# Operand stacks of two attention loops built by DMA, bank and row copies moved to ScalarE, first loads split over two queues

## The chip, the cores and the metric

The kernel runs on the 8 cores of one Trainium2 chip. Core c works on batch element c alone and no data passes between cores. The time is device microseconds (us) of the slowest core. TensorE (PE in the profile) multiplies matrices into the eight banks of PSUM. VectorE (DVE), ScalarE (ACT) and GpSimd (POOL) do the rest, and SyncE (SP) issues the DMAs. Each engine works through its own instructions in program order and waits on semaphores.

## The reference

Four layers, each an attention part and a feed-forward part, both with a modulated layer norm (h = norm(x) * (1 + c) + s) and a gated residual. The change bears on the attention parts of layers 2 and 3:

```
# L2: 16 heads of 8 dimensions, causal
attn = jnp.einsum('bhqd,bhkd->bhqk', q, k) * scale
attn = jnp.where(causal[None, None], attn, -jnp.inf)
out  = jnp.einsum('bhqk,bhkd->bhqd', softmax(attn), v)
# L3: 8 heads of 16 dimensions, values of width 128
scores = jnp.einsum('bhsd,bhtd->bhst', q, k) / jnp.sqrt(dk)
att = jnp.einsum('bhst,bhtd->bhsd', softmax(scores), v)
out = att.reshape(S, B, D, H).sum(axis=-1).reshape(B, S, D)
```

In the kernel every core holds 512 positions (T) of one batch element, channels on the partitions, x as a 128 x 512 tile.

## The kernel before

All weights are loaded by DMAs that SP issues in one list (`loads`, L2239). Its first entries are the positions, the norm constants, x, the columns (with the bias row, under one semaphore) and the first modulation weights. The first layer norm (`ln_pe`, L390 and L394) needs x and the norm constants.

Both attention parts run through `att_pe`, `att_act`, `att_dve` and `att_pool`; a = 0, width 8 is layer 2 (called a2 below), a = 1, width 16 is layer 3 (a3). Queries and keys are each split into three bf16 parts. A **stack** is a 128 x 512 bf16 tile whose rows are six products of parts of a head's dimensions, and, in rows set apart, the (negated) row maximum, so that one bf16 matmul gives exact scores. a2 takes two heads to a stack (a pair, 8 pairs, 4 steps to a pair, 32 steps). a3 takes one head to a stack (two stacks to a pair, 4 pairs, 16 steps). Each stack for q and for k is built on TensorE: three matmuls of a choosing matrix with the three parts (L1292) into bank 6 (`X_BANK`), then ScalarE copies the bank out (L1385 for q, L1388 for k). In a2, each pair's q stack is built at the step before that pair starts (step number 4p of the pair before), its k stack three steps later. In a3 one stack is built in each of the steps 0 to 11.

Per step n, in TensorE's order: the next stack if one is due; the transposed scores of step n-7 (L1331), which ScalarE turns into exponentials (L1411; in a2 GpSimd cuts the diagonal block, L1440); the values product of step n-9, or n-10 in the second half (L1350, fp32), into bank 7; at n % 4 == 1 the transposes of the row maxima of the pair before (L1360); then the scores of step n for both halves (L1374), each of which waits until VectorE has taken the maximum out of that half's bank in the step before (L1483 in a2, L1486 in a3). After the transposes, ScalarE copies two rows from bank 6 into the q stack (L1418) and VectorE two rows for the second half (L1474). The transposed scores of a pair's first step need both.

Halfway, the values bank is emptied: VectorE copies two blocks of 32 rows to `oT` (L1459) and ScalarE takes the logarithm of two blocks of sums (L1395), and TensorE waits for both before the next values product.

Filler matmuls on zeros (L370, `warm()`) stand ahead of chosen waits, their numbers in the table `WARM`.

## Time and profile before

| | us |
|---|---|
| Median of 3 runs | 364.44 (362.06 to 365.5) |
| The profiled execution's own time | 363.05 |
| Its span, first to last instruction of the slowest core (core 7) | 361.3 |
| Spans of the 8 cores | 356.3 to 361.3 |
| TensorE, VectorE, ScalarE, GpSimd busy | 333.3, 213.0, 153.2, 33.8 |
| a2 loop, first stack to last values product | about 132.9 to 198.9 |
| a3 loop | about 260.6 to 309.8 |

Times in the rows are counted from the span's start. A timeline row gives start, duration, engine, line, operation, what it writes and reads with shapes, the count of merged instructions, and in square brackets the engine's idle time before it and what ended that. Matmul ends are modelled, so the distance between starts is the surer measure; an fp32 matmul shows as two records.

### The profile page before, as it was taken

To read this page: it belongs to the slowest core of one execution; us is meant where nothing else is said; L and a number is where in the kernel's file an instruction comes from. 1 tells how busy PE (TensorE), PEld (TensorE's weight loads), DVE (VectorE), ACT (ScalarE), POOL (GpSimd) and SP (SyncE) were. 2 spreads that over 40 slices of the span, in tenths; PEclk is the share of its full clock that TensorE was granted. 3 is DMA by queue.
4 is the path that set the end of the run, shared out by engine and by line. 5 is a ranking of instruction groups with operands and counts; after the bars stand their busy time and mean duration, and the time that the engine had idled before them with its cause. 6 is when DMAs were issued, how large, how long until landed. Compare 5 with 4: busy or idle time off the path is not lost.

```text
span 361.3 us, 6092 instructions; the slowest of 8 cores (356.3 to 361.3 us)
## 1 busy us (share of the span) xinstructions
PE 333.3 (92%) x2451; PEld 189.3 (52%) x2451; DVE 213.0 (59%) x559; ACT 153.2 (42%) x265; POOL 33.8 (9%) x74
## 2 busy tenths in 40 slices
PE   6999969999898999999798989999999999998996
PEld 3777658558673564233223644446644222677773
DVE  5644614477566668777773457753577572347763
ACT  2323231537444462665655425222735668230131
POOL 5000004000000024222213000000120000000000
PEclk9999988999999999999989999999999999999999
DMA  7999938200000000000000200000000000000000
GB/s 145 320 317 255 297 98 263 87 2 5 4 0 1 2 0 0 3 1 2 0 0 3 96 22 1 0 0 0 2 0 2 0 0 2 1 2 1 2 0 29
DMA packets 8046, 17.72 MB, mean 49 GB/s; under 512 B 3183, under 2 KB 5713, under 8 KB 7378
## 3 DMA queue, kind: packets, MB, share of 16 engines
q1 hardware_dynamic: 8018, 17.33, 16.1%
q8 instruction: 19, 0.31, 0.4%
q14 instruction: 9, 0.07, 0.1%
HBM read 17.07 MB, written 0.26 MB: 48 GB/s over the span
## 4 chain that ended last, share of the span: by engine, by line
PE 69%; DVE 18%; ACT 6%; issue 4%; DMA 1%; SPq 0%; DVEq 0%; ACTq 0%
PE banks L1350 8%; PE banks L370 7%; PE banks L1292 6%; PE banks L1374 4%; PE banks L1331 3%; PE banks L390 3%; DVE banks L1483 3%; PE banks L394 2%; PE banks L1567 2%; PE banks L1568 2%; PE banks L566 2%; DVE tiles L1474 1%; DMA X<-in_x 1%; ACT rstd L407 1%; PE banks L582 1%
## 5 line engine op out<-in xcount | busy, mean ns | idle before, releaser
L370 PE MATMUL banks<-zerosb_wide,zerosb 128*128 128x256 bf16 x512 | 69.1, 280 | 1.3 <-POOL zerosb_wide L2269 1.3
L370 PEld LDWEIGHTS banks<-zerosb_wide,zerosb 128*128 128x128 bf16 x512 | 50.2, 102 | 18.3 <-issue 7.0
L1411 ACT ACTIVATE wide<-banks 128x1024 f32<-128x1024 f32 (+3 forms) x48 | 38.2, 809 | 9.0 <-PE banks L1331 8.7
L1350 PE MATMUL banks<-wide 128*64 128x512 f32 (+3 forms) x192 | 40.6, 512 | 0.5 <-ACT rstd L1395 0.5
L1483 DVE CUSTOM_DVE_ANT_0 banks<-banks,const 128x128 f32<-128x128 f32 (+3 forms) x64 | 30.7, 511 | 10.9 <-PE banks L1374 10.3
L1374 PE MATMUL banks<-tiles 128*128 128x512 bf16 (+4 forms) x96 | 24.7, 334 | 3.7 <-DVE small L1483 3.0
L1292 PE MATMUL banks<-tiles,f 128*128 128x512 bf16 x96 | 26.2, 389 | 1.1 <-DVE tiles L1474 0.4
L1486 DVE TENSOR_REDUCE small<-banks 128x1 f32<-128x512 f32 x32 | 20.5, 685 | 6.4 <-PE banks L1374 6.3
L1374 PEld LDWEIGHTS banks<-tiles 64*128 64x128 bf16 (+1 forms) x96 | 7.5, 94 | 25.3 <-DVE small L1483 11.7
L1331 PE MATMUL banks<-tiles 128*128 128x512 bf16 (+4 forms) x96 | 20.2, 333 | 0.2 <-ACT tiles L1418 0.2
L404 ACT ACTIVATE sq<-banks 128x256 f32<-128x256 f32 x18 | 6.9, 384 | 31.3 <-PE banks L390 31.0
L1350 PEld LDWEIGHTS banks<-wide 128*64 128x64 f32 x192 | 10.2, 136 | 14.4 <-issue 10.3
L1388 ACT ACTIVATE tiles<-banks,const 128x512 bf16<-128x512 f32 x13 | 8.9, 688 | 19.8 <-PE banks L1292 19.8
L1440 POOL TENSOR_SCALAR_AFFINE_SELECT wide<-wide 128x256 f32<-128x256 f32 x32 | 13.0, 407 | 45.1 <-ACT wide L1411 44.8
L1385 ACT ACTIVATE tiles<-banks 128x512 bf16<-128x512 f32 x16 | 9.6, 597 | 12.7 <-PE banks L1292 12.7
L1459 DVE COPY sq<-banks 32x512 f32<-32x512 f32 x8 | 5.5, 685 | 15.1 <-PE banks L1350 15.1
L1292 PEld LDWEIGHTS banks<-tiles,f 128*128 128x128 bf16 x96 | 7.3, 98 | 12.7 <-issue 3.7
L417 DVE TENSOR_TENSOR sq<-banks,rstd 128x256 f32<-128x256 f32 x14 | 5.3, 419 | 14.1 <-ACT rstd L410 14.1
L1331 PEld LDWEIGHTS banks<-tiles 64*128 64x128 bf16 (+1 forms) x96 | 5.9, 95 | 14.1 <-issue 7.3
L1474 DVE CAST tiles<-banks 2x512 bf16<-2x512 f32 x12 | 8.4, 697 | 6.0 <-PE banks L1360 5.9
L390 PE MATMUL banks<-X,const 128*128 128x256 f32 x28 | 9.3, 465 | 2.4 <-DMA X<-in_x 2.2
L1429 POOL TENSOR_TENSOR wide<-state,const 128x1024 f32<-128x1024 f32 x2 | 4.7, 2360 | 71.7 <-ACT state L1220 71.7
(464 smaller groups left out, 566.2 us busy)
## 6 DMA issues: line engine op xcount, KB each, us to landing
f<-in_stack_const SPq DMA_DIRECT2D x1, 3072.0 KB, 12.9
f<-in_L_ffn_f SPq DMA_DIRECT2D x1, 2048.0 KB, 15.8
f<-in_f_down SPq DMA_DIRECT2D x1, 2048.0 KB, 21.5
turned<-in_f_turned SPq DMA_DIRECT2D x1, 1728.0 KB, 12.1
wide<-in_wmod SPq DMA_DIRECT2D x1, 1152.0 KB, 9.0
wide<-in_mask SPq DMA_DIRECT2D x1, 1024.0 KB, 5.4
wide<-in_L_attn_Wv SPq DMA_DIRECT2D x1, 512.0 KB
w<-in_L_ffn_w SPq DMA_DIRECT2D x2, 256.0 KB, 12.3
```

The lines of the kernel that those rows point to most:

```text
L370: nc.tensor.matmul(ps[place["bank"]][:, 0:256], zerosb[:], zerosb_wide[:], start=True, stop=True)
L390: nc.tensor.matmul(b[v], k("center"), src[:, half_of(v)], start=True, stop=True).then_inc(sem(f"ln_mean{th}"), 1)
L1292: i = nc.tensor.matmul(ps[bank], choose[:, a, j, which, tile_of(width, unit), :], parts[a][which][j], start=(j == 0), stop=(j == 2))
L1331: i = nc.tensor.matmul(banks[:, t_banks(t).start + half, o:T], k_stack[s][r, 128 * j:128 * j + 128], q_stack[s][r, o:T], start=True, stop= ...
L1350: i = nc.tensor.matmul(ps[PV_BANK][64 * half:64 * half + 64, o:T], values[:, c:c + 64], exps[:, ring(v).start + half, o:T], start=v % (ste ...
L1374: nc.tensor.matmul(ps[S_BANK[half]][:, 0:L], q_stack[s][r, 128 * i:128 * i + 128], k_stack[s][r, 0:L], start=True, stop=True, tile_positio ...
L1385: nc.scalar.activation(q_stack[tile_of(width, unit)], ps[bank], ACT.Copy).then_inc(sem("att_stA"), 1)
L1411: nc.scalar.activation(exps[:, ring(t), o:T], banks[:, t_banks(t), o:T], ACT.Exp).then_inc(sem("att_exp"), 1)
L1440: nc.gpsimd.affine_select(exps[:, ring(t), o:o + 128], exps[:, ring(t), o:o + 128], [[0, 2], [1, 128]], ALU.is_ge, 0.0, base=0, channel_mu ...
L1474: nc.vector.tensor_copy(q_stack[s][96:98, :], ps[X_BANK][96:98, :]).then_inc(sem("att_mrowD"), 1)
L1483: nc.vector.tensor_tensor_reduce(ps[S_BANK[half]][:, 0:L], ps[S_BANK[half]][:, 0:L], k("causal")[:, T - L:T], 1.0, -3.0e38, ALU.add, ALU.m ...
L1486: nc.vector.tensor_reduce(top, ps[S_BANK[half]], AX.X, ALU.max).then_inc(sem("att_max"), 1)
```

## The change

It has five parts.

1. **Stacks.** TensorE builds only the stacks of pairs 0 and 1 (`BUILT`: 2 units in a2, 4 in a3). For the others SP writes the parts' rows, repeated as the products need them, into an image in DRAM (12 DMAs in a2, 6 in a3), waits for these, and reads the stacks from the image (12 and 8 DMAs of 128 KB). Rows that never change are written to the image once, ahead, by 8 DMAs. The rows' order in a stack changes accordingly, and the choosing table shrinks from 3072 KB to 1152 KB.
2. **Row copies.** The two rows that VectorE copied (L1474) are now copied by ScalarE, right behind its own two rows.
3. **Bank copy.** Halfway, ScalarE copies the whole values bank to `oT`; TensorE waits for that alone. The logarithms are taken two steps later, from `oT`.
4. **Start.** SP's list begins with x, then the columns and the first modulation weights. ScalarE's queue issues the norm constants, the positions and the bias row, ahead of its table load.
5. **Fillers.** `WARM` is keyed by place; numbers stay, those of places that are gone go with them.

```diff
-PRODUCTS = ((0, 0, 1, 1, 0, 2), (0, 1, 0, 1, 2, 0))
+PRODUCTS = ((0, 0, 0, 1, 1, 2), (0, 1, 2, 0, 1, 0))
+BUILT = {HD4: 2, D16: 4}
...
-            if unit >= 8 or (width == 8 and n % 4 in (1, 2)):
+            if unit >= BUILT[width] or (width == 8 and n % 4 in (1, 2)):
...
+        def pairs_loaded(engine, width, p):
+            if p >= 2:
+                engine.wait_ge(sem("pairs%d" % p), 32 if width == 8 else 32 + 64)
+        def pairs_sync(sync, width, a):
+            order = [(0, 0, "_hi", 1), (1, 0, "_hi", 2), (0, 1, "_mid", 1), (1, 1, "_mid", 2), (0, 2, "_parts", 1), (1, 2, "_parts", 2)]
+            for which, part, made, count in order:
+                sync.wait_ge(sem(name + made), at(name + made, count))
...
+                        sync.dma_start(to[half][:, slots], src[...].broadcast_to([64, n, 256])).then_inc(sem("image"), 16)
...
+            sync.wait_ge(sem("image"), 16 * (12 if width == 8 else 12 + 6))
+            for p in range(2, 8 if width == 8 else 4):
+                for tile in ((p,) if width == 8 else (p, p + 4)):
+                    for which in range(2):
...
+                        sync.dma_start(u[4 * which + tile // 2]..., from_image).then_inc(sem("pairs%d" % p), 16)
...
                     if j == 0:
                         pe.wait_ge(sem("att_mrowA"), pb + p + 1)
-                        pe.wait_ge(sem("att_mrowD"), pb + p + 1)
...
                     if v == steps // 2:
-                        pe.wait_ge(sem("att_log"), 2 * a + 1)
                         pe.wait_ge(sem("att_o"), 2 * a + 1)
...
                     if i == 0:
+                        pairs_loaded(pe, width, p)
...
+            def first_half_out():
+                act.wait_ge(sem("att_pv"), sb_ + steps // 2)
+                nc.scalar.activation(oT[:], ps[PV_BANK], ACT.Copy).then_inc(sem("att_o"), 1)
...
                 if pv_due(width, n) == steps // 2 - 1:
+                    first_half_out()
+                if pv_due(width, n) == steps // 2 + 1:
                     log_of_sums(0)
...
-                    nc.scalar.activation(q_stack[m][row:row + 2, :], ps[X_BANK][32:34, :], ACT.Copy).then_inc(sem("att_mrowA"), 1)
+                    nc.scalar.activation(q_stack[m][row:row + 2, :], ps[X_BANK][32:34, :], ACT.Copy)
+                    nc.scalar.activation(q_stack[stack_of(width, m, 1)[0]][96:98, :], ps[X_BANK][96:98, :], ACT.Copy).then_inc(sem("att_mrowA"), 1)
...
-            "pos_in": [(pos_i, d["positions"])],
-            "ln_consts_in": [const_part("center", "freq")],
             "x_in": [(X[:], d["x"])],
-            "columns_in": [(columns[:], d["columns"]), (bias_row[:, 0:384], d["bias_row"])],
+            "columns_in": [(columns[:], d["columns"])],
...
+        loads_act = {
+            "ln_consts_in": [const_part("center", "freq")],
+            "pos_in": [(pos_i, d["positions"])],
+            "bias_in": [(bias_row[:, 0:384], d["bias_row"])],
+        }
```

TensorE in a2, one pair in the steady part of the loop, before (from the transposes of the maxima; L1374 scores, L1331 transposed scores, L1350 values product, L1292 a stack):

```order
L1360 MATMUL banks<-identb,max_part 128x128 x4
L1374 MATMUL banks<-tiles 128x256 x2
L1331 MATMUL banks<-tiles 128x128 x2
L1350 MATMUL banks<-wide 64x384 x2
L1374 MATMUL banks<-tiles 128x384 x2
L1292 MATMUL banks<-tiles,f 128x512 x3
L1331 MATMUL banks<-tiles 128x512 x2
L1350 MATMUL banks<-wide 64x256 x2
L1374 MATMUL banks<-tiles 128x512 x2
L1292 MATMUL banks<-tiles,f 128x512 x3
L1331 MATMUL banks<-tiles 128x384 x2
L1350 MATMUL banks<-wide 64x128 x2
```

The same place in the change (L1406 transposes of maxima, L1422 scores, L1377 transposed scores, L1395 values product):

```order
L1406 MATMUL banks<-identb,max_part 128x128 x4
L1422 MATMUL banks<-tiles 128x256 x2
L1377 MATMUL banks<-tiles 128x128 x2
L1395 MATMUL banks<-wide 64x384 x2
L1422 MATMUL banks<-tiles 128x384 x2
L1377 MATMUL banks<-tiles 128x512 x2
L1395 MATMUL banks<-wide 64x256 x2
L1422 MATMUL banks<-tiles 128x512 x2
L1377 MATMUL banks<-tiles 128x384 x2
L1395 MATMUL banks<-wide 64x128 x2
```

The two groups of three stack matmuls are gone; the rest stands in the same order. ScalarE in a2, at the half of the loop, before (L1411 exponentials, L1395 logarithms of the sums, L1418 its row copy, L1388 a k stack out of its bank, L1385 a q stack):

```order
L1385 ACTIVATE tiles<-banks 128x512
L1411 ACTIVATE wide<-banks 128x2x384
L1395 ACTIVATE rstd<-banks 32x512 x2
L1411 ACTIVATE wide<-banks 128x2x256
L1418 ACTIVATE tiles<-banks 2x512
L1411 ACTIVATE wide<-banks 128x2x128
L1388 ACTIVATE tiles<-banks,const 128x512
L1411 ACTIVATE wide<-banks 128x1024
L1411 ACTIVATE wide<-banks 128x2x384
```

and in the change (L1466 exponentials, L1451 the whole bank's copy, L1476 and L1477 the two row copies, L1446 logarithms):

```order
L1466 ACTIVATE wide<-banks 128x2x384
L1451 ACTIVATE sq<-banks 128x512
L1466 ACTIVATE wide<-banks 128x2x256
L1476 ACTIVATE tiles<-banks 2x512
L1477 ACTIVATE tiles<-banks 2x512
L1466 ACTIVATE wide<-banks 128x2x128
L1466 ACTIVATE wide<-banks 128x1024
L1446 ACTIVATE rstd<-sq 32x512 x2
L1466 ACTIVATE wide<-banks 128x2x384
```

The logarithms moved behind two row copies and two exponentials, one copy of the bank stands in their old place, and the stack copies are gone. TensorE in a3, from the scores of step 3 to those of step 6, before:

```order
L1374 MATMUL banks<-tiles 128x512 x2
L370 MATMUL banks<-zerosb_wide,zerosb 128x256 x3
L1292 MATMUL banks<-tiles,f 128x512 x3
L1374 MATMUL banks<-tiles 128x512 x2
L1292 MATMUL banks<-tiles,f 128x512 x3
L370 MATMUL banks<-zerosb_wide,zerosb 128x256 x7
L1360 MATMUL banks<-identb,max_part 128x128 x4
L1374 MATMUL banks<-tiles 128x512 x2
L370 MATMUL banks<-zerosb_wide,zerosb 128x256 x4
L1292 MATMUL banks<-tiles,f 128x512 x3
L1374 MATMUL banks<-tiles 128x512
```

and in the change:

```order
L1422 MATMUL banks<-tiles 128x512 x4
L391 MATMUL banks<-zerosb_wide,zerosb 128x256 x7
L1406 MATMUL banks<-identb,max_part 128x128 x4
L1422 MATMUL banks<-tiles 128x512 x3
L391 MATMUL banks<-zerosb_wide,zerosb 128x256 x2
L1422 MATMUL banks<-tiles 128x512
```

Stacks and the fillers that stood ahead of them left from step 4 on.

## Rows read from the trace of the kernel before

**Rows 1.** Timeline of the start: start us, duration us, engine, line, operation.

```profile
0.81 0.39 SPq L2239 DMA_DIRECT2D tiles<-in_positions  x1
1.25 0.41 SPq L2239 DMA_DIRECT2D const<-in_const  x1
1.71 0.43 SPq L2239 DMA_DIRECT2D X<-in_x  x1
...
6.28 2.08 PE L390 MATMUL banks<-X,const 128*128 128x256 f32 x4 [2.22 <-DMA X<-in_x]
...
7.58 0.21 ACT L2260 ACTIVATE tiles<-columns 128x4 f32<-128x4 f32 x1 [5.49 <-DMA tiles<-in_bias_row]
```

**Rows 2.** Chain of work that ended last, a2: start us, us, what.

```profile
160.02 0.75 PE banks L1292 x3
```

**Rows 3.** Timeline of one pair of a2 in its steady part.

```profile
154.09 0.40 PE L1374 MATMUL banks<-tiles 64*128 64x128 bf16 x2
...
155.98 0.59 ACT L1418 ACTIVATE tiles<-banks 2x512 bf16<-2x512 f32 x1 [0.63 <-PE banks L1360]
155.98 0.70 DVE L1474 CAST tiles<-banks 2x512 bf16<-2x512 f32 x1 [0.62 <-PE banks L1360]
...
157.30 0.73 PE L1374 MATMUL banks<-tiles 64*128 64x384 bf16 x2 [0.29 <-DVE small L1483]
...
159.63 0.39 PE L1374 MATMUL banks<-tiles 64*128 64x512 bf16 x2
...
161.32 0.14 DVE L1483 DVE_READ_ACCUMULATOR2_ANT small<- 128x1 f32 x1
161.34 0.40 PE L1374 MATMUL banks<-tiles 64*128 64x128 bf16 x2
```

**Rows 4.** Stretches: us, busy of PE, PEld, DVE, ACT, POOL, clock, DMA share, GB/s.

```profile
154.00:161.30 7.30, 6.94 (x46) 2.23 (x42) 5.25 (x21) 4.41 (x8) 1.63 (x4) 1.00 0.00 0
...
176.00:180.00 4.00, 2.38 (x16) 0.74 (x15) 3.78 (x13) 3.36 (x6) 1.22 (x3) 0.95 0.00 0
180.00:184.00 4.00, 4.00 (x17) 0.99 (x15) 1.42 (x6) 1.60 (x2) 0.07 (x1) 0.62 0.00 0
```

**Rows 5.** Timeline around the half of a2's loop, where the values bank is emptied.

```profile
174.13 0.39 PE L1374 MATMUL banks<-tiles 64*128 64x512 bf16 x2
...
176.50 1.37 DVE L1459 COPY sq<-banks 32x512 f32<-32x512 f32 x2
...
178.37 0.55 PE L1374 MATMUL banks<-tiles 64*128 64x256 bf16 x2 [1.31 <-DVE small L1483]
...
183.62 0.39 PE L1374 MATMUL banks<-tiles 64*128 64x512 bf16 x2
```

**Rows 6.** Timeline of a3: scores of steps 4, 11 and 12, one step's maxima, a wait.

```profile
271.10 0.59 PE L1374 MATMUL banks<-tiles 128*128 128x512 bf16 x2
...
271.74 1.28 DVE L1486 TENSOR_REDUCE small<-banks 128x1 f32<-128x512 f32 x2
...
287.80 0.61 PE L1374 MATMUL banks<-tiles 128*128 128x512 bf16 x2
...
289.78 0.60 PE L1374 MATMUL banks<-tiles 128*128 128x512 bf16 x2
...
301.06 0.60 PE L1331 MATMUL banks<-tiles 128*128 128x512 bf16 x2 [0.22 <-ACT tiles L1418]
```

**Rows 7.** Timeline: last parts of a2 made, and pair 2's first scores.

```profile
131.50 1.29 DVE L1021 TENSOR_TENSOR tiles<-tiles 128x512 bf16<-128x512 f32 x2 [0.38 <-ACT tiles L1036]
...
146.70 0.55 PE L1374 MATMUL banks<-tiles 64*128 64x128 bf16 x2
```

**Rows 8.** DMA issues: what, count, KB each, median us from issue to landing.

```profile
wide<-in_mask SPq DMA_DIRECT2D x1, 1024.0 KB, 5.4
out<-X SPq DMA_DIRECT2D x2, 128.0 KB, 1.8
```

More of the change, by code:

```diff
@@ L94, in constant_table, with slots_of, term_rows @@
     return np.concatenate([np.asarray(v, dtype=np.float32) for v in parts.values()], axis=1), at
[L97 to L108 removed]
+PRODUCTS = ((0, 0, 0, 1, 1, 2), (0, 1, 2, 0, 1, 0))
+SLOTS = {HD4: (0, 1, 2, 3, 5, 6), D16: (2, 0, 4, 1, 5, 3)}
+MAX_SLOT = {HD4: 4, D16: 6}
+BUILT = {HD4: 2, D16: 4}
+def slots_of(width, which, part):
+    at = sorted(s for s, q in zip(SLOTS[width], PRODUCTS[which]) if q == part)
+    return slice(at[0], at[-1] + 1, at[1] - at[0] if len(at) > 1 else 1)
+def term_rows(width):
+    c = np.arange(8 * width)
+    term = np.full(8, 6)
+    for n, s in enumerate(SLOTS[width]):
+        term[s] = n
+    return term[c // width], c % width
 def bf16_bits(values):
@@ L359, in tanh_tables, with warm @@
                 nc.scalar.preload_act_table_set(tables["now"])
-        place = {"warm": 0, "bank": 7}
-        def warm():
+        place = {"bank": 7}
+        def warm(key):
             if place["bank"] is None:
                 return
-            spot = place["warm"]
-            place["warm"] += 1
-            for _ in range(WARM[spot] if spot < len(WARM) else 0):
+            for _ in range(WARM.get(key, 0)):
                 nc.tensor.matmul(ps[place["bank"]][:, 0:256], zerosb[:], zerosb_wide[:], start=True, stop=True)
@@ L2257, in _ @@
         def _(act):
+            for group, copies in loads_act.items():
+                for dst, src in copies:
+                    act.dma_start(dst, src).then_inc(sem(group), 16)
             log_exp_tables()
```

241 lines of the change are left out of this document (131 added, 110 removed), and 13 rows, old and new, of tables (SHARED, WARM).

## Prediction

> **What bounds the kernel now.** I read the chain of waits first. In the attention loops it runs mostly on TensorE, and groups of three stack matmuls recur in it at 0.75 us each [rows 2]. Then the stretches: in one pair of a2 TensorE is busy 6.94 of 7.30 us, VectorE 5.25, ScalarE 4.41 [rows 4]. So TensorE sets the rhythm there and the others have room. The timeline of that pair shows the period: the first scores of one pair start at 154.09, those of the next at 161.34, 7.25 us later [rows 3]. Inside it TensorE waits only once, 0.29 us at 157.30, for a maximum that VectorE delivers late because its row copy (0.70 us at 155.98) came in between [rows 3]. Around the half of the loop it is different. The distance from a pair's last scores to the next pair's last scores is 183.62 - 174.13 = 9.49 us [rows 5], where TensorE waits 1.31 us for maxima that stand behind VectorE's bank copy of 1.37 us [rows 5]. After that wait it runs four us at a granted clock of 0.62, a mix of the levels 2.4 and 1.2 GHz [rows 4]. At the start TensorE waits for x, which is the third DMA that SP issues, at 1.71 us, and is used at 6.28 [rows 1].
>
> **Stacks in a2, steady pairs.** Pairs 2 to 5 each hold two stack groups: 7.25 - 2 x 0.75 = 5.75 us. Not all of it is won. From the fourth scores (159.63) to the next pair's first (161.34) TensorE now takes 1.71 us, 0.96 without the stack. The second half's scores need VectorE's last maximum of the fourth step, which ends at 161.32 + 0.14 = 161.46, 1.83 us after 159.63 [rows 3]. So a new wait for VectorE of about 0.7 us opens (its second scores could otherwise start about 0.2 after the first, at 1.16). Against it stands the wait of 0.29 that goes with the row copy. 5.75 + 0.7 - 0.3 = 6.15, a saving of 1.1 a pair, 4.4 for four. Pair 1 also loses both groups, but fillers stay in front of its scores and no values products run yet: it is paced by VectorE already, and I give it 0.8. Pair 0 keeps its stacks, pair 7 never had any: 0.
>
> **The half of a2.** The new bank copy is one ScalarE instruction of 128 x 512. Nearest row: a ScalarE copy of 2 x 512 from a bank takes 0.59 [rows 3], and the width, not the partitions, sets the time of these operations (the VectorE row of 2 x 512 takes 0.70 and two of 32 x 512 take 1.37, rows 3 and 5). The next values product comes two steps later, so the copy lies under transposed scores, maxima and scores. The logarithms read `oT` and nobody waits for them until the end. The pair then takes what a steady one takes, and 9.49 becomes 6.1: 3.4 saved, the slow-clock stretch included, since the wait that preceded it is gone.
>
> **Row copies.** Two on ScalarE in a row cost 2 x 0.59 = 1.18 where each engine did one. From the transposes to the first transposed scores of that pair lie two steps of TensorE work, in a2 the scores at 157.30 and all that stands ahead of them among it, 1.3 us after the copies start at 155.98 [rows 3], and then a values product of about 1 us, so the second copy is covered. Without cover it costs 0.59 a pair. That happens for the last pair, where no scores stand between: 0.3 lost in a2. ScalarE per steady pair: 4.41 minus two stack copies (at least 0.59 each) plus 0.59 is 3.8 of 6.15. Queued behind the copies is one exponential, which a values product needs two steps later. The Trainium skill (ScalarE: Activation LUTs, Rules for kernel authors) says that simple elementwise work belongs on VectorE, where it can be up to three times faster per element; here the same copy out of PSUM reads 0.59 on ScalarE against 0.70 on VectorE, so I go by the row. By the rule the copies would be dearer where they are put, and rival B would be the forecast.
>
> **Stacks in a3.** The loop's steps 0 to 3 keep theirs. Scores of step 4 start at 271.10, those of step 11 at 287.80, 16.7 us [rows 6]. After the change steps 5 to 8 are paced by VectorE: two maxima take 1.28 [rows 6], say 1.35 a step with the handshake. From its start on step 4 at 271.74: step 4 to 273.0, then the maxima transposes behind seven fillers, step 5 to 274.5, step 6 to 275.8, step 7 to 277.1, the casts 0.6, step 8 from 277.7. TensorE in step 9: transposed scores, first values product, transposes, about 1.8 us behind step 8's second scores at 277.5, so scores 9 at about 279.4. From there a step without a stack takes 289.78 - 287.80 = 1.98 [rows 6], so scores 11 start at 283.4: 4.4 saved. At a3's half the gain is nil: before, the transposed scores of the last pair start at 301.06, held by ScalarE's row copy [rows 6]. Now ScalarE has a bank copy of 0.6, an exponential and two row copies there in place of two logarithms, an exponential and one row copy, and reaches the same point.
>
> **The DMAs.** SP can write the last parts when they are made, 131.50 + 1.29 = 132.8 [rows 7]. Two issues of about 0.4 [rows 1], a landing of 1.8 as for the output's 128 KB [rows 8], the waits, then two reads for pair 2 with two more issues and at most 5.4 (what 1024 KB take, [rows 8]), more likely 2: pair 2 is loaded at about 138.5, at worst 142. Its scores are wanted at about 146.70 - 1.1 = 145.6 [rows 7]. Later pairs are wanted every 6.15 us and their two reads issued every 0.9. So the waits are covered by 3.5 to 7 us, in a3 by more (steps 0 to 7 take 16 us). If that cover were gone, each late us is a us of the time.
>
> **Start.** x is issued at 0.81 in place of 1.71. It now shares the DMA engines with the norm constants from ScalarE's queue, so between 0 and 0.9 is won; I take 0.7, near the upper end, as before the constants' bytes were also in flight ahead of x. ScalarE's three issues (about 1.3) and table load lie in its idle 5.49 us ahead of 7.58 [rows 1], an idle time that the bias row ended, which no longer counts. The Trainium skill (DMA: Bandwidth & Descriptors, Issuing engines are not separate DMA queues) says that a second issuing engine saves only issue time; that would cap this term at the two issues, 0.9, and leaves my 0.7. No run here shows it yet.
>
> **Sum.** 0.7 + 0.8 + 4.4 + 3.4 - 0.3 + 4.4 = 13.4. I keep back 1.0, for a3 and early a2 now leave TensorE idle more of the time, and the one stretch with little work (2.38 of 4 us busy) was followed by one at clock 0.62 [rows 4]. 361.3 - 12.4 = 348.9 in span. The profiled execution's own time is 1.75 above its span and the median another 1.39 above that: 352.0 us for the median, 0.966 of before.
>
> **Rivals.** A, the clock: wherever stacks leave, TensorE falls to 1.2 GHz and its products take twice as long. For it: rows 4. Against: in a steady pair it would still be busy about 5.4 of 6.15. Each such stretch of four us costs about 1.0 to 1.5; four more of them give 357. B, ScalarE becomes the bound: the copies, exponentials and bank copy queue up and TensorE waits 0.6 at each of 12 row copies, 7.2 in all: 359. For it: the wait at 301.06 [rows 6]. Against: 3.8 busy of 6.15. C, slower than before: the reads come late. The price is linear: pair 2's stacks are needed at 145.6, and since 13 us are won elsewhere, it turns into a loss only if they land after about 158 (for the one per cent, 162), or each of the ten later loads holds TensorE over 1.3 us. That gives 368 for 16 us of lateness beyond the cover. For it: no row shows a write to DRAM read back. Against: all sizes in rows 8. D, the change brings nothing at the stacks since VectorE's maxima pace both loops: then only the half, the start and VectorE's freed copies count, 5 to 6 us: 358.5. Against: TensorE's 6.94 busy of 7.30 [rows 4].
>
> **Chances.** Forecast (348 to 355) 0.68; A 0.12; B 0.06; D 0.06; C 0.04; better than all terms, under 348, 0.04. The range 347.5 to 358 takes in A and part of the others. One per cent (3.6 us) is about what a measurement of this kernel can tell from no change. Faster by over that (under 360.8): all but C and the tails of B and D, 0.92. Within it 0.04, slower 0.04.
>
> **What would show it.** In the profile after: pairs of a2 about 6.1 to 6.2 us apart (7.25 if the stacks were free; 6.9 under B or D); a wait of scores for VectorE's maxima of the step before at each pair's start; no slow clock after a2's half and the pair there near 6; no idle of TensorE ended by a DMA in either loop (else C); transposed scores not released by the second row copy (else B); x used at about 5.6; scores 4 to 11 of a3 about 12.3 us apart. A granted clock under 0.9 in stretches that now read 1.00 would mean A. The prediction is wrong if a pair's period does not shrink, whatever the start does.

## The result and the profile after

The changed kernel takes 347.88 us (median of 4 runs, 346.83 to 348.6) against 364.27 us, a ratio of 0.9554 with an interval of 0.9502 to 0.9607. The forecast was 352.0, so the gain is 16.4 us where 12.3 were forecast (12.4 from the median of three runs that stood before it). Some executions of any of these kernels show the cores of one die at a lower granted clock and take some per cent longer; the medians and ratios here and below leave them out. The profiled execution has a span of 346.1 us and its own time is 347.91.

| us, mean of the 8 cores | before | after | gain | forecast |
|---|---|---|---|---|
| x used by TensorE (inside the next row, not in the sum) | 6.19 | 4.74 | 1.5 | |
| a2's first stack matmul | 130.14 | 129.02 | 1.1 | 0.7 |
| a2, to its output projection | 69.00 | 59.97 | 9.0 | 8.3 |
| from there to a3's first stack matmul | 58.94 | 58.94 | 0.0 | 0 |
| a3, to its last sums | 51.96 | 46.61 | 5.35 | 4.4 |
| kept back | | | | -1.0 |
| sum | | | 15.5 | 12.4 |

The stages are read from each core's timeline of TensorE. The remaining 0.9 of the 16.4 lies between the mean of the cores and the slowest one, and between one execution and the median. From the page, and from the list of the cores (span, mean granted clock):

```profile
span 346.1 us, 5966 instructions; the slowest of 8 cores (339.1 to 346.1 us)
PE 319.2 (92%) x2381; PEld 184.7 (53%) x2381; DVE 199.7 (58%) x543; ACT 150.8 (44%) x259; POOL 33.7 (10%) x74
tiles<-image SPq DMA_DIRECT2D x20, 128.0 KB, 2.9
```

```profile
core 2: 339.7 us, clock 1.000
...
core 5: 346.1 us, clock 0.970
```

TensorE is busy 14 us less and VectorE 13 us less. ScalarE is only 2.4 us below before: it lost the stack copies and got the row and bank copies. The cores differ more than before: core 2 never left the full clock (2.4 GHz), core 5 did, and that is told below.

**The start**, where [rows 1] stood (timeline of core 5):

```profile
0.80 0.41 ACTq L2324 DMA_DIRECT2D const<-in_const  x1
0.81 0.39 SPq L2293 DMA_DIRECT2D X<-in_x  x1
...
5.48 2.05 PE L411 MATMUL banks<-X,const 128*128 128x256 f32 x4 [1.42 <-DMA const<-in_const]
5.54 0.21 ACT L2327 ACTIVATE tiles<-columns 128x4 f32<-128x4 f32 x1 [1.91 <-DMA columns<-in_columns]
```

x is used at 5.48 here, and what comes last is now the norm constants, not x, on all eight cores.

**One pair of a2**, where [rows 3] stood (timeline of core 5; L1422 scores, L1395 values product, L1476 and L1477 the two row copies):

```profile
158.37 0.23 PE L1422 MATMUL banks<-tiles 64*128 64x128 bf16 x1 [0.34 <-DVE small L1533]
158.63 1.08 PE L1395 MATMUL banks<-wide 128*64 128x512 f32 x4
...
160.08 0.59 ACT L1476 ACTIVATE tiles<-banks 2x512 bf16<-2x512 f32 x1 [0.73 <-PE banks L1406]
160.68 0.59 ACT L1477 ACTIVATE tiles<-banks 2x512 bf16<-2x512 f32 x1
161.04 0.51 PE L1422 MATMUL banks<-tiles 64*128 64x384 bf16 x2
...
162.28 0.71 PE L1422 MATMUL banks<-tiles 64*128 64x512 bf16 x2
163.61 0.21 PE L1422 MATMUL banks<-tiles 64*128 64x128 bf16 x1
164.17 0.23 PE L1422 MATMUL banks<-tiles 64*128 64x128 bf16 x1 [0.35 <-DVE small L1533]
164.44 1.08 PE L1395 MATMUL banks<-wide 128*64 128x512 f32 x4
```

The period is 164.44 - 158.63 = 5.81 us instead of 7.25. The forecast wait is there: the second scores of a pair (164.17) stand behind VectorE's maximum, 1.89 us behind the fourth step's scores (1.83 was worked out from [rows 3]). The wait of 0.29 in the middle of the pair is gone: the scores at 161.04 follow with no bracket.

**The half of a2** (timeline of core 5; L1451 the bank copy, L1406 the transposes of the maxima), where [rows 5] stood:

```profile
169.72 0.59 ACT L1451 ACTIVATE sq<-banks 128x512 f32<-128x512 f32 x1
...
170.82 0.40 PE L1406 MATMUL banks<-identb,max_part 128*128 128x128 bf16 x4 [0.51 <-DVE max_part L1545]
...
176.41 0.40 PE L1406 MATMUL banks<-identb,max_part 128*128 128x128 bf16 x4
```

and the same two sets of transposes before (core 7):

```profile
176.66 0.40 PE L1360 MATMUL banks<-identb,max_part 128*128 128x128 bf16 x4 [0.31 <-DVE max_part L1495]
...
186.16 0.40 PE L1360 MATMUL banks<-identb,max_part 128*128 128x128 bf16 x4
```

The whole bank goes out in 0.59 us, as long as two rows do. The next transposes stand at 176.41: 5.59 us on, where 9.50 lay between the two before.

### The profile page after: what moved, and what is told of

It reads as the page before. It is cut to its first block, busy times and chain, and to the rows that moved or that the text cites. A ratio compares the mean times of both kernels' runs of the same rounds, so it can differ in the third digit from the quotient of the medians.

```text
span 346.1 us, 5966 instructions; the slowest of 8 cores (339.1 to 346.1 us)
## 1 busy us (share of the span) xinstructions
PE 319.2 (92%) x2381; PEld 184.7 (53%) x2381; DVE 199.7 (58%) x543; ACT 150.8 (44%) x259; POOL 33.7 (10%) x74
## 4 chain that ended last, share of the span: by engine, by line
PE 69%; DVE 19%; ACT 7%; issue 4%; DMA 1%; DVEq 0%; ACTq 0%
PE banks L1395 9%; PE banks L391 7%; PE banks L1422 4%; PE banks L411 3%; DVE banks L1533 3%; PE banks L1377 3%; PE banks L415 3%; PE banks L1342 3%; PE banks L1617 2%; PE banks L1618 2%; DVE small L1536 2%; PE banks L587 2%; DMA const<-in_const 1%; ACT rstd L428 1%; PE banks L603 1%
## 5 line engine op out<-in xcount | busy, mean ns | idle before, releaser
L391 PE MATMUL banks<-zerosb_wide,zerosb 128*128 128x256 bf16 x502 | 67.8, 281 | 1.3 <-POOL zerosb_wide L2336 1.3
L391 PEld LDWEIGHTS banks<-zerosb_wide,zerosb 128*128 128x128 bf16 x502 | 49.3, 102 | 17.8 <-issue 7.0
L1466 ACT ACTIVATE wide<-banks 128x1024 f32<-128x1024 f32 (+3 forms) x48 | 38.5, 811 | 12.7 <-PE banks L1377 11.7
L1395 PE MATMUL banks<-wide 128*64 128x512 f32 (+3 forms) x192 | 41.3, 520 | 0.0
L1422 PE MATMUL banks<-tiles 128*128 128x512 bf16 (+4 forms) x96 | 26.3, 334 | 5.5 <-DVE small L1533 3.5
L1536 DVE TENSOR_REDUCE small<-banks 128x1 f32<-128x512 f32 x32 | 20.4, 686 | 6.3 <-PE banks L1422 6.2
L1422 PEld LDWEIGHTS banks<-tiles 64*128 64x128 bf16 (+1 forms) x96 | 7.8, 94 | 29.0 <-DVE small L1533 13.5
L1377 PE MATMUL banks<-tiles 128*128 128x512 bf16 (+4 forms) x96 | 21.7, 329 | 0.8 <-ACT tiles L1477 0.7
L1395 PEld LDWEIGHTS banks<-wide 128*64 128x64 f32 x192 | 10.2, 138 | 15.1 <-issue 12.9
L1519 DVE COPY sq<-banks 32x512 f32<-32x512 f32 x4 | 2.8, 690 | 18.3 <-PE banks L1395 18.3
L415 PE MATMUL banks<-sq,const 128*128 128x256 f32 x36 | 11.7, 456 | 0.1
L1476 ACT ACTIVATE tiles<-banks 2x512 bf16<-2x512 f32 x12 | 7.1, 589 | 10.5 <-PE banks L1406 10.4
L1377 PEld LDWEIGHTS banks<-tiles 64*128 64x128 bf16 (+1 forms) x96 | 5.9, 95 | 9.5 <-issue 3.2
L428 ACT ACTIVATE rstd<-banks,const 128x256 f32<-128x256 f32 x18 | 8.3, 476 | 4.2 <-PE banks L415 4.2
L1702 ACT ACTIVATE wide<-banks 128x512 f32<-128x512 f32 x8 | 4.8, 598 | 12.2 <-PE banks L1618 12.2
L1342 PE MATMUL banks<-tiles,f 128*128 128x512 bf16 x36 | 9.2, 381 | 0.2
## 6 DMA issues: line engine op xcount, KB each, us to landing
f<-in_L_ffn_f SPq DMA_DIRECT2D x1, 2048.0 KB, 16.4
```

The costliest lines, as they stand in the source:

```text
L391: nc.tensor.matmul(ps[place["bank"]][:, 0:256], zerosb[:], zerosb_wide[:], start=True, stop=True)
L415: nc.tensor.matmul(b[2 + v], mean_m, s[:, half_of(v)], start=True, stop=True).then_inc(sem(f"ln_var{th}"), 1)
L428: nc.scalar.activation(r[:, half_of(v)], b[2 + v], ACT.Ln, bias=k("eps")[:, 0:1]).then_inc(sem(f"ln_log{th}"), 1)
L1342: i = nc.tensor.matmul(ps[bank], choose[:, j, which, 2 * a + unit, :], parts[a][which][j], start=(j == 0), stop=(j == 2))
L1377: i = nc.tensor.matmul(banks[:, t_banks(t).start + half, o:T], k_stack[s][r, 128 * j:128 * j + 128], q_stack[s][r, o:T], start=True, stop= ...
L1395: i = nc.tensor.matmul(ps[PV_BANK][64 * half:64 * half + 64, o:T], values[:, c:c + 64], exps[:, ring(v).start + half, o:T], start=v % (ste ...
```

## Where a2's microseconds went

The fairest ruler in a2 is the distance between two like instructions. These are the distances between the transposes of the row maxima (before L1360, after L1406), one set to a pair, each column from one core's timeline. Of before it is core 7, of after core 2, whose clock reads 1.00 throughout. The other columns are runs that are told of below. Only where the clock falls do the cores of a run differ by more than 0.05 us: in the first two intervals of the three columns on the right, and at the half (before 9.47 to 9.89, rows alone 7.93 to 9.47, bank back 8.36 to 8.66, rows back 7.38 on one core).

| between the sets of pairs | before | rows alone | bank alone | the three but stacks | after | after, rows back | after, bank back |
|---|---|---|---|---|---|---|---|
| 1 and 2 | 6.67 | 6.46 | 6.68 | 6.46 | 5.79 | 6.01 | (slow clock) |
| 2 and 3 | 7.24 | 6.67 | 7.25 | 6.67 | 5.80 | 6.39 | 5.81 |
| 3 and 4 | 7.25 | 6.67 | 7.25 | 6.66 | 5.81 | 6.39 | 5.80 |
| 4 and 5 | 7.25 | 6.66 | 7.26 | 6.67 | 5.80 | 6.39 | 5.81 |
| 5 and 6 | 6.62 | 6.04 | 6.62 | 6.04 | 5.37 | 5.76 | 5.36 |
| 6 and 7, the half | 9.50 | 9.42 | 6.87 | 6.68 | 5.59 | 6.01 | 8.46 |
| 7 and the first behind it | 6.23 | 5.89 | 6.15 | 5.89 | 5.90 | 6.23 | 5.90 |

Two such rows of before (core 7, sets 3 and 4), and two of after (core 2, sets 4 and 5):

```profile
155.54 0.40 PE L1360 MATMUL banks<-identb,max_part 128*128 128x128 bf16 x4
...
162.79 0.40 PE L1360 MATMUL banks<-identb,max_part 128*128 128x128 bf16 x4
```

```profile
153.36 0.40 PE L1406 MATMUL banks<-identb,max_part 128*128 128x128 bf16 x4
159.16 0.40 PE L1406 MATMUL banks<-identb,max_part 128*128 128x128 bf16 x4
```

In a steady pair the two causes add to within 0.01 us: the row copy is worth 0.58 (7.25 to 6.67 with the stacks there, 6.39 to 5.80 without them), the stacks 0.87 (6.67 to 5.80) or 0.86 (7.25 to 6.39).

The forecast had 0.8 for the stacks (1.5 less the new wait of 0.7), which is what they gave, and 0.3 for the row copy, the idle time in the bracket of 157.30 [rows 3]. That bracket is only half of it. Of before (core 7), and of the run with the row copies alone on ScalarE (core 3), TensorE's timeline from a values product to the stack behind the scores:

```profile
156.14 0.87 PE L1350 MATMUL banks<-wide 128*64 128x384 f32 x4
...
157.97 0.82 PE L1292 MATMUL banks<-tiles,f 128*128 128x512 bf16 x3
```

```profile
155.61 0.87 PE L1348 MATMUL banks<-wide 128*64 128x384 f32 x4
156.41 0.51 PE L1372 MATMUL banks<-tiles 64*128 64x384 bf16 x2
156.85 0.82 PE L1292 MATMUL banks<-tiles,f 128*128 128x512 bf16 x3
```

From the values product to the scores it is 157.30 - 156.14 = 1.16 before and 0.80 here, and from the scores to the stack 0.67 before and 0.44 here. The first difference (0.36) is the wait for the first half's maximum. The second (0.23) is a wait for the second half's maximum inside a row that merges two scores: its 0.73 [rows 3] is 0.51 when VectorE is free. A merged row shows only the idle time ahead of its first instruction.

## The experiments

Before on the chips of these runs: 362.57 us for the first four, 361.9 for the second four (a_norows to a_dummy), 361.96 for the last four. a2 and a3 are the stages of the first table, as means of the 8 cores.

| run | median | ratio to before, interval | a2 | a3 |
|---|---|---|---|---|
| b_start | 361.8 | 0.9986, 0.9954 to 1.0019 | 68.88 | 51.95 |
| b_rows | 360.92 | 0.9946, 0.9903 to 0.9989 | 65.84 | 53.43 |
| b_bank | 358.53 | 0.9879, 0.9841 to 0.9917 | 66.12 | 51.23 |
| b_all3 | 356.93 | 0.983, 0.9794 to 0.9865 | 63.29 | 52.72 |
| a_norows | 350.69 | 0.9684, 0.9629 to 0.9738 | 63.02 | 47.03 |
| a_nobank | 351.97 | 0.9714, 0.9659 to 0.9768 | 62.52 | 47.31 |
| a_late7 | 356.95 | 0.9866, 0.9815 to 0.9917 | 62.17 | 53.70 |
| a_dummy | 355.82 | 0.9824, 0.977 to 0.9879 | 63.08 | 51.62 |
| a_dmaonly | 355.57 | 0.9814, 0.9766 to 0.9862 | 64.41 | 47.75 |
| a_again | 347.59 | 0.9603, no interval | 60.55 | 46.60 |
| a_fill2 | 344.81 | 0.9537, 0.9496 to 0.9578 | 58.42 | 46.60 |
| a_fill3 | 346.74 | 0.9575, 0.9532 to 0.9618 | 58.64 | 46.60 |

The first four put one part of the change into the kernel before, or three.

**The start alone (b_start).**

```diff
-            "pos_in": [(pos_i, d["positions"])],
-            "ln_consts_in": [const_part("center", "freq")],
             "x_in": [(X[:], d["x"])],
-            "columns_in": [(columns[:], d["columns"]), (bias_row[:, 0:384], d["bias_row"])],
+            "columns_in": [(columns[:], d["columns"])],
...
+            for group, copies in loads_act.items():
+                for dst, src in copies:
+                    act.dma_start(dst, src).then_inc(sem(group), 16)
```

> The kernel before with the new start alone (x first on SP's queue, norm constants, positions and bias row on ScalarE's). My theory: x is used about 0.7 us earlier and that reaches the end, 363.6 us against 364.3. Rival: the gain is lost before the first attention loop, where TensorE pauses for some us with no wait that the profile shows; then the first stack of a2 starts as late as before and the time is 364.3.

x is used 1.2 us earlier in the mean (6.19 to 5.00) and the loops are unchanged. The whole is 0.9986 with 1 inside the interval: the term is too small for this measurement. Between x and a2 the cores spread by 2.4 to 6.7 us, depending on the run (a2 starts between 125.5 and 133.1 us over all of them), so 1 us at the start need not reach the slowest core. Taken over all profiles, a2 starts at 129.54 us in the mean of the four kernels with the old start and at 128.83 in that of the ten with the new one: 0.7 us, as forecast, but no more than single runs differ by (128.20 to 129.25 with the new start).

**The row copies alone (b_rows).**

```diff
-                    pe.wait_ge(sem("att_mrowD"), pb + max_due(width, n - n % 4 + 1) + 1)
...
-                    nc.scalar.activation(q_stack[m][row:row + 2, :], ps[X_BANK][32:34, :], ACT.Copy).then_inc(sem("att_mrowA"), 1)
+                    nc.scalar.activation(q_stack[m][row:row + 2, :], ps[X_BANK][32:34, :], ACT.Copy)
+                    nc.scalar.activation(q_stack[stack_of(width, m, 1)[0]][96:98, :], ps[X_BANK][96:98, :], ACT.Copy).then_inc(sem("att_mrowA"), 1)
...
-                    nc.vector.tensor_copy(q_stack[s][96:98, :], ps[X_BANK][96:98, :]).then_inc(sem("att_mrowD"), 1)
```

> The kernel before with the row copies alone moved from VectorE to ScalarE; stacks stay on TensorE. Theory as predicted: 0.3 us a pair in a2, about 2 us in all, 362. Second theory, from the profile after: freeing VectorE of its 0.70 us copy is worth the whole 0.7 a pair while VectorE's maxima release TensorE, about 5 us in a2, 359. Rival: TensorE's own work bounds the loop, nothing is won, and the last pair loses 0.3: 364.5.

a2 gains 3.2 us, 0.58 in each steady pair, and a3 loses 1.5, which neither theory had; 1.65 us of the median are left. The loss is in the profile of b_rows (core 3; waits of TensorE within a3: line, what it waited for, us in total, times, longest):

```profile
PE banks L1292 <- ACT tiles L1417: 1.4, 2, 0.9
PE banks L1329 <- ACT tiles L1417: 0.8, 1, 0.8
```

The stack matmuls (L1292) write the bank that the row copies empty, and two copies in a row hold it longer than one on each engine did. Before, the same two waits are 0.4 (for VectorE's copy) and 0.2.

**The bank copy alone (b_bank).**

```diff
-                        pe.wait_ge(sem("att_log"), 2 * a + 1)
...
+            def first_half_out():
+                act.wait_ge(sem("att_pv"), sb_ + steps // 2)
+                nc.scalar.activation(oT[:], ps[PV_BANK], ACT.Copy).then_inc(sem("att_o"), 1)
...
+                    first_half_out()
+                if pv_due(width, n) == steps // 2 + 1:
                     log_of_sums(0)
```

> The kernel before with the halfway bank copy alone moved to ScalarE and the logarithms put two steps later. Theory: the wait of 1.31 us and the slow clock behind it in a2 go, 2.0 to 2.5 us, nothing in a3: 362. Rival: the slow clock comes anyway, 1.3 us: 363.

a2 gains 2.9 us, 2.63 of it in the one interval at the half (9.50 to 6.87), and a3 0.7 where nothing was expected. Before, all eight cores drop to 1.2 GHz at a2's half; in b_bank none does. In a3 TensorE waited there for the logarithms before (core 7), and no longer does:

```profile
299.76 1.08 PE L1350 MATMUL banks<-wide 128*64 128x512 f32 x4 [0.48 <-ACT rstd L1395]
```

**The three without the DMA's stacks (b_all3).** The edits of b_start, b_rows and b_bank together.

```diff
+                nc.scalar.activation(oT[:], ps[PV_BANK], ACT.Copy).then_inc(sem("att_o"), 1)
...
+                    nc.scalar.activation(q_stack[stack_of(width, m, 1)[0]][96:98, :], ps[X_BANK][96:98, :], ACT.Copy).then_inc(sem("att_mrowA"), 1)
...
+                    act.dma_start(dst, src).then_inc(sem(group), 16)
```

> The kernel before with start, row copies and bank copy, and all stacks still built on TensorE: the change without its DMA part. Theory: the three parts add up to 5 to 8 us, 357 to 359, and the stacks are worth the remaining 9 to 11. Rival (VectorE's handshake paces the loops, stacks hide behind it): within 2 us of the changed kernel's 347.9.

The kernel gains 5.6 us. a2 gains 5.71, the sum of the two parts less 0.33 (3.16 + 2.88), and a3 is 0.8 above before. Against after, what is left for the DMA's stacks is 3.3 in a2 and 6.1 in a3. The 3.3 are what a slow clock, told of under a_fill2, leaves: against a_fill2's a2 of 58.42 it is 4.9.

**After, with the second row copy back on VectorE (a_norows), or the old half (a_nobank).**

```diff
-                    nc.scalar.activation(q_stack[stack_of(width, m, 1)[0]][96:98, :], ps[X_BANK][96:98, :], ACT.Copy).then_inc(sem("att_mrowA"), 1)
...
+                    nc.vector.tensor_copy(q_stack[s][96:98, :], ps[X_BANK][96:98, :]).then_inc(sem("att_mrowD"), 1)
```

> The changed kernel with the second row copy back on VectorE. Theory: with the stacks gone VectorE releases TensorE at nearly every step, so its 0.70 us copy costs up to its length a pair: 0.5 to 0.7 in 7 pairs of a2 and some in a3, 3.5 to 6 us, 352 to 354. Rival B (ScalarE's two copies in a row hold TensorE): this kernel is as fast or faster, 347.

```diff
+                        pe.wait_ge(sem("att_log"), 2 * a + 1)
...
-                    first_half_out()
-                if pv_due(width, n) == steps // 2 + 1:
                     log_of_sums(0)
...
+                if pv_due(width, n) == steps // 2 - 1:
+                    out_of_bank(0)
```

> The changed kernel with the old halfway step (VectorE copies two blocks, ScalarE takes the logarithms from the bank, TensorE waits for both). Theory: 1.4 us of VectorE in a2 and the slow clock behind it come back, 2 to 3.5 us, 350 to 351.5. Rival: it hides in the room that the stacks left, under 1 us: 348.5.

Taking the rows back costs 3.05 us in a2 and 0.4 in a3, taking the bank copy back 2.55 and 0.7. The a2 figures are differences of means that hold the slow clock on both sides; the intervals are the surer measure, and by them the bank copy is worth 2.87 at the half (8.46 to 5.59). From this side too the row copies are worth 0.59 a steady pair, and here they gain in a3, since no stack needs their bank any more.

**The loads held back (a_late7).** SP waits until the scores of steps 0 to 6 are done before it reads the image.

```diff
+            sync.wait_ge(sem("att_s"), 64 * a + 2 * 7)
             for p in range(2, 8 if width == 8 else 4):
```

> The changed kernel with the reads of the image held back until the scores of step 6 are done in each loop, so that pair 2's stacks are issued about one step ahead of use. Theory: the loads then land 2.9 us after issue, pair 2 waits in a2 about 2.5 to 4 us and in a3 about 3 to 4.5 (four reads), later pairs nothing: 354 to 356. Rival (loads have much more cover than that or come in far faster): under 2 us, 349. It also gives the price of a late load and the cover that is there.

First what the cover is in after (core 5: SP's writes of the image, SP's reads, pair 2's first scores):

```profile
128.60 7.90 SPq L1318 DMA_DIRECT2D image<-tiles  x12
...
137.98 7.47 SPq L1328 DMA_DIRECT2D tiles<-image  x12
...
144.89 0.21 PE L1422 MATMUL banks<-tiles 64*128 64x128 bf16 x1 [0.26 <-DVE small L1533]
```

The second read is issued at 137.98 + 0.62 = 138.6 (7.47 for 12), and with the 2.9 to land pair 2 is there at about 141.5. Its scores come at 144.89 and wait for VectorE, not for a DMA: 3.4 us of cover. With the reads held back (slowest core, 6: SP's reads, and TensorE's scores in a2 and a3 that they delay):

```profile
143.22 8.60 SPq L1329 DMA_DIRECT2D tiles<-image  x12
...
146.53 0.29 PE L1423 MATMUL banks<-tiles 64*128 64x128 bf16 x2 [2.08 <-DMA tiles<-image]
...
273.32 1.03 PE L1423 MATMUL banks<-tiles 128*128 128x512 bf16 x2 [4.79 <-DMA tiles<-image]
```

In a2 the reads are issued 5.2 us later, which less the cover of 3.4 makes 1.8; the wait is 2.08 us (1.8 to 2.7 over the cores). The mean of a2 grows by 2.2, but that is not the price, since six cores of after have a slow clock in it already. Here all eight have one. The two that had none in after, 2 and 7, wait 2.71 and 2.16 us and pay 4.7 and 3.7 (58.13 to 62.87, 58.36 to 62.10). In a3 core 6 waits 4.79 us and pays 6.9 (46.65 to 53.54); in the mean of the cores it is 7.1 for a wait of 5.0, where 3 to 4.5 were expected. The stretches of the same core there (us; busy of PE, PEld, DVE, ACT, POOL with counts; clock, DMA share, GB/s) show why it is more than the wait:

```profile
270.00:274.00 4.00, 0.68 (x2) 0.28 (x3) 0.03 (x1) 0.00 (x0) 0.00 (x0) 0.72 0.45 150
274.00:278.00 4.00, 4.00 (x13) 1.13 (x12) 1.26 (x2) 1.33 (x2) 0.00 (x0) 0.50 0.16 57
```

Behind the wait the clock reads 0.50, all of it the 1.2 GHz level, and the next stretch is full of slow products.

**TensorE's old work as a dummy (a_dummy).** The DMAs build the stacks, and TensorE does three matmuls at each of the 20 old places, whose result nobody uses.

```diff
+                    pe.wait_ge(sem("att_stA"), st0 + 2 * BUILT[width])
+                    for j in range(3):
+                        nc.tensor.matmul(ps[X_BANK], choose[:, j, n % 2, 2 * a, :], parts[a][n % 2][j], start=(j == 0), stop=(j == 2))
```

> The changed kernel with three matmuls of the old stacks' size into bank 6 at each place where a stack was built (60 more matmuls), their result unused, no copies on ScalarE. Theory: what the DMA stacks save is TensorE's time; 12 groups in a2 and 8 in a3 at 0.75 us are 15 us less the waits they fill (0.7 a pair in a2, part of a3's early steps): 8 to 11 us, 356 to 359. Rival: what was saved is the round trip through ScalarE's stack copies: 1 to 4 us, 349 to 352.

a2 is 63.08 (b_all3: 63.29) and a3 51.62 (b_all3: 52.72). The pairs (core 3, transposes of the maxima) lie 6.67 apart, as with real stacks:

```profile
153.30 0.40 PE L1413 MATMUL banks<-identb,max_part 128*128 128x128 bf16 x4
...
159.97 0.40 PE L1413 MATMUL banks<-identb,max_part 128*128 128x128 bf16 x4
```

So in a2's steady pairs the stacks leaving is TensorE's time alone: ScalarE's stack copies were free there. The interval at the half is 0.2 shorter without them (6.68 in b_all3, 6.45 here). The clock falls on no core in this a2, as in b_all3. In a3, 5.0 of the 6.1 us come back. The other 1.1 can't be put down to ScalarE: seven fillers of a3 left with the stacks (53 before, 46 here) and did not return, and seven in a row take 0.76 us of TensorE. What is left for the stack copies was not separated. The dummies also wait for ScalarE's row copies, as the stacks did, so that wait is in both.

**The DMA's stacks alone (a_dmaonly).** After, with rows, bank copy and start put back.

```diff
-                    first_half_out()
...
+                    nc.vector.tensor_copy(q_stack[s][96:98, :], ps[X_BANK][96:98, :]).then_inc(sem("att_mrowD"), 1)
...
+            "pos_in": [(pos_i, d["positions"])],
```

> The changed kernel with row copies, halfway step and start all put back: the DMA stacks alone. From the runs so far (mean over the cores): rows alone took 3.2 us off a2 and added 1.5 to a3, the bank copy alone took 2.9 and 0.7, and putting either back in the changed kernel costs 3.1 and 0.4, or 2.6 and 0.7. If the parts add up, this kernel has an a2 of about 65.6, an a3 of about 47.7, and about 354.5 us. Rival (each part only pays where the others are there): a2 above 67.

This kernel gains 6.4 us. With b_all3's 5.6 that makes 12.0, and the change gave 14.4 on the same chip (361.96 to 347.59) and 16.4 in its own runs. The intervals of the ratios reach 1.3 to 1.9 us to each side, so the medians alone hardly show that the parts are worth more together; the stages do. In a3 the DMA's stacks alone gain 4.2, the three others lose 0.8, and all together gain 5.35, since the bank that the row copies held is wanted by no stack. In a2 the parts add up where the clock doesn't fall ahead of the half (core 2: 5.7 and 5.0 alone, 10.7 together), and in the means they give less together (5.7 and 4.6, but 9.0). a2 is 64.41 where adding the parts up had given 65.6, and a3 47.75 for 47.7.

**After again, and with more fillers (a_again, a_fill2, a_fill3).** These three ask what the clock takes. a_fill2 adds 11 filler matmuls of 128 x 256 in a2's steps 4, 7 and 8. a_fill3 adds 18 in steps 4, 5, 7 and 8, not the 20 that its expectation names (520 fillers in its profile against 502). The second part of the edit lets fillers write to bank 7 until the first values product.

```diff
-    "att8 2 scores 0": 3, "att8 2 scores 1": 1, "att8 4 stack": 3, "att8 5 maximum": 4, "att8 6 scores 0": 7,
+    "att8 2 scores 0": 3, "att8 2 scores 1": 1, "att8 4 stack": 3, "att8 4 stacks": 5, "att8 4 scores 1": 2, "att8 7 scores 0": 1, "att8 8 scores 0": 1, "att8 8 scores 1": 2, "att8 5 maximum": 4, "att8 6 scores 0": 7,
...
                 if n == LAG:
+                    place["bank"] = PV_BANK
+                if n == LAG + PV_LAG:
                     place["bank"] = None
```

> The changed kernel unchanged, beside the next two on the same chip: a2 of 58.2 us on cores without a slow clock in pairs 1 to 3, 59.7 to 61.7 on the others, the median near 347.9.

> The changed kernel with 11 more filler matmuls in a2, in TensorE's waits at steps 4, 7 and 8, where it idles 2 of 4 us on every core ahead of the slow clock. Theory: idle time there lets the clock fall to 1.2 GHz, and a2 is 58.2 to 58.5 us on all cores in place of a mean of 60.0; the slowest core wins up to 3 us, 345 to 347 for the kernel. Rival: the clock falls whatever stands in these waits; a2 stays at a mean of 60 or grows by what the fillers push back.

> As the kernel before it, with 20 more fillers in place of 11. Theory: no slow clock either, but the fillers now push scores back, a2 of 58.8 to 59.5 on all cores. If the lighter one still shows slow stretches on some cores and this one none, it is the faster of the two; if both show them, the fillers are not what matters.

The stretches of four us from a2's start show what happens. After, core 1:

```profile
133.15:137.15 4.00, 2.90 (x14) 1.05 (x13) 3.39 (x13) 0.69 (x1) 2.65 (x2) 1.00 0.31 76
137.15:141.15 4.00, 3.87 (x23) 1.97 (x23) 2.51 (x15) 1.18 (x2) 0.00 (x0) 0.71 0.83 157
141.15:145.15 4.00, 3.44 (x15) 0.76 (x12) 3.47 (x15) 2.43 (x3) 1.22 (x3) 0.50 0.87 209
145.15:149.15 4.00, 4.00 (x19) 0.91 (x17) 1.18 (x5) 1.56 (x3) 0.41 (x1) 0.51 0.01 5
149.15:153.15 4.00, 3.56 (x26) 1.22 (x24) 3.47 (x15) 2.43 (x3) 1.22 (x3) 1.00 0.00 0
```

The stretch from 133.15 holds pair 1's beginning, where two stacks stood: TensorE is busy 2.90 of 4 us in it. The clock falls in the next and stays at 1.2 GHz for about ten us. Core 2 has the same idle and keeps the full clock:

```profile
131.40:135.40 4.00, 2.78 (x14) 1.05 (x13) 3.48 (x13) 0.69 (x1) 2.43 (x2) 1.00 0.30 76
```

So the idle alone does not decide it, and what picks the cores is not shown. Before, core 7 at the same distance from a2's start:

```profile
136.90:140.90 4.00, 4.00 (x20) 1.47 (x19) 3.39 (x12) 0.79 (x2) 2.62 (x2) 1.00 0.00 0
```

And a_fill2, core 6, the same stretches:

```profile
132.36:136.36 4.00, 3.78 (x21) 1.57 (x20) 3.39 (x13) 0.69 (x1) 2.66 (x2) 1.00 0.31 71
136.36:140.36 4.00, 3.97 (x29) 1.97 (x28) 3.17 (x18) 1.74 (x3) 0.00 (x0) 1.00 0.77 185
140.36:144.36 4.00, 3.82 (x26) 1.19 (x26) 3.13 (x14) 2.72 (x5) 1.27 (x3) 1.00 0.67 180
```

a2 by core, 0 to 7, says how much it is:

| run | a2 by core | mean |
|---|---|---|
| after | 59.70 61.72 58.13 59.70 61.50 59.67 61.01 58.35 | 59.97 |
| a_again | 59.70 59.71 58.11 62.99 59.50 61.70 63.02 59.67 | 60.55 |
| a_fill2 | 58.47 58.47 58.25 58.47 58.26 58.47 58.49 58.46 | 58.42 |
| a_fill3 | 58.70 58.70 58.46 58.69 58.47 58.69 58.70 58.69 | 58.64 |

Of the changed kernel a core pays between 0 and 4.9 us for the slow clock in a2, and which core pays how much changes from run to run. Two cores of a_again, 3 and 6, lie above the 61.7 that was expected, since their clock falls at the half too: that interval takes 6.91 and 6.93 us there, and 5.59 on all cores of after. With fillers no core pays any more: all eight stay within 0.25 us of each other. The fillers themselves cost 0.1 us on the core that did not need them (core 2, 58.13 to 58.25), 7 more of them 0.2 on top, less than the 58.8 to 59.5 that was expected of a_fill3. a_fill2 is 2.8 us faster than a_again (344.81 to 347.59): none of its four runs is above 346.61, and of the eight runs of the changed kernel none is below 346.83. It beats both kernels. a_fill3's runs (345.36 to 347.51) overlap with a_fill2's (344.59 to 346.61), so the two can't be ranked by their times alone; its a2 is 0.2 us longer on every core.

The Trainium skill (TensorE: Matmul & The Clock Gate, Part 1) says that the throttled clock is the default state and that activity releases it. The trace agrees in that the slow stretch at 141.15 stands behind the idle one at 133.15, and filling the latter takes it away on all eight cores of a_fill2 and of a_fill3.

## Why the forecast was right in sum, and which of its steps missed

352.0 was made of a span of 348.9, of 1.75 around it and of 1.39 to the median. The span is 346.1, so the terms were 2.8 us short. Around it lie 1.81, as worked out. The median is then 0.03 below the profiled time where 1.39 above was carried over from before: of the 4.1 us between 352.0 and 347.88, 2.8 are in the terms and 1.3 in this offset of one execution against a median. 347.88 lies just outside the narrower range, 348 to 355, which had a chance of 0.68, and in "better than all terms", which had 0.04; it lies inside the range of 347.5 to 358. That it isn't further off is partly luck, as errors cancel. At full clock a2 gained 10.7 where 8.3 were forecast, and a3 5.35 for 4.4, and the slow clock took back 1.7 where 1.0 was kept for it.

**Right.** The mechanism and the sign: TensorE sets the rhythm in a2, and its busy time less gives a shorter period. The stacks' share of it (0.8, measured 0.87), with the new wait on VectorE at each pair's start (1.83 worked out, 1.89 measured). Pair 1 (0.8, measured 0.88 where the clock does not fall). No idle of TensorE that a DMA ended in either loop, the loads in time, though less so than thought. The half without a slow clock, in the profile after: 9.49 to about 6.1 was forecast, and the intervals read 9.50 and 5.59 (in a_again two cores of eight have it slow). Of these 3.9 the bank copy is 2.63 (b_bank) to 2.87 (a_nobank), the rest comes from stacks and rows as in other pairs.

**Mis-sized: the row copy.** "Against it stands the wait of 0.29 that goes with the row copy": it is worth 0.58 a pair. The scores of both halves waited, and the second wait lay inside a merged row. That turns the forecast period of 6.15 into 5.80, and with the interval at 5.37 the pairs 2 to 5 give 5.6 us instead of 4.4. "Without cover it costs 0.59 a pair. That happens for the last pair": there the sign was wrong, the last interval falls from 6.23 to 5.90 and returns to 6.23 in a_norows. Freeing VectorE was worth more than the second copy on ScalarE cost, there too.

**Mis-sized: a3.** Scores 4 to 11 (timeline of core 5; L1422 scores, L1536 maxima, L1377 transposed scores), where [rows 6] stood:

```profile
260.86 0.90 PE L1422 MATMUL banks<-tiles 128*128 128x512 bf16 x2 [0.61 <-DVE small L1536]
261.86 4.90 DVE L1536 TENSOR_REDUCE small<-banks 128x1 f32<-128x512 f32 x8
...
272.76 0.60 PE L1422 MATMUL banks<-tiles 128*128 128x512 bf16 x2
...
285.81 0.61 PE L1377 MATMUL banks<-tiles 128*128 128x512 bf16 x2 [0.66 <-ACT tiles L1477]
```

They take 272.76 - 260.86 = 11.9 instead of 12.3. VectorE is the pace-setter of steps 5 to 8 as forecast, but the maxima run back to back: eight in 4.90, 1.22 a step where 1.35 was taken. "At a3's half the gain is nil" was wrong as well: the bank copy is worth 0.7 there (b_bank 0.73, a_nobank 0.70). The forecast had looked at the wait at 301.06 alone and left out the 0.48 us for the logarithms at 299.76. The last pair's transposed scores do wait for the second row copy, 0.66 us at 285.81 against 0.22 in [rows 6]. That is rival B, once, and not at all twelve row copies.

**The reserve and rival A.** 1.0 us was kept back for a slow clock. On core 2, at full clock, a2 gained 10.7 (68.84 to 58.13), in the mean 9.0: 1.7 were given back, and 2.2 in a_again. So rival A's mechanism is real, but its place is a2's beginning, in the pairs 0 and 1 where the loop is not yet full, and not the steady pairs, whose clock reads 1.00. A cover for it stands in the same place, and that is a_fill2.

**The loads.** "Two issues of about 0.4" after the last parts was the step that missed: the writes' 12 issues take 7.90 us, 0.66 each, so SP is still at them when the last parts are made (132.1 on core 5), and ends at 136.5. The two reads of a pair take 1.24 where 0.9 was taken. Pair 2 is loaded at about 141.5, near the late end of what was forecast (138.5, at worst 142). The cover is then 3.4 us, just under the 3.5 to 7 of the forecast. The linear price of lateness in rival C does not hold: on cores that otherwise keep the full clock a2 pays 4.7 and 3.7 us for waits of 2.71 and 2.16, and a3 on core 6 6.9 for 4.79, since a slow clock is added.

**The start.** x is used 1.5 us earlier in the mean, 1.2 in b_start. The Trainium skill (DMA: Bandwidth & Descriptors, Issuing engines are not separate DMA queues) says that a second issuing engine saves only the time of issuing. That would be the 0.9 between 1.71 and 0.81, and in the mean of the cores the measurement is above it by 0.3 to 0.6. What gave the rest wasn't separated: the order of the loads on SP changed in the same edit. a2 starts 1.1 earlier in this pair of profiles, within a spread of 6 us over the cores, and 0.7 over all of them.

**Rival D** (the stacks bring nothing, as VectorE paces both loops) falls with a_dummy: giving TensorE its old stack matmuls back costs 3.1 us in a2 (4.7 against a_fill2) and 5.0 in a3.

## What to carry to other kernels

Take the worth of a change from the distance between two like instructions in neighbouring rounds of a loop, not from the idle times in brackets: a row that merges two instructions hides the wait between them, and here that was half the worth of the row copy. After work has left TensorE, look at the granted clock in the places where it now idles, core by core, and fill the idle ahead of the slow stretch with cheap matmuls: eleven of them gave 2.8 us here, and made the cores alike in a2. A mean over cores that holds such a slow clock hides costs: a late load seemed to cost 2.2 us, and cost 3.7 and 4.7 on the two cores that had been at full clock. Parts of a change that use one bank are not worth the same alone as together: two row copies on ScalarE cost a3 1.5 us while stacks were built through that bank, and gained 0.4 when they weren't.
